# A six-block latent network on one core: the last self-attention gets q and k by block transposes on VectorE, with V projected last and its bias added on GpSimd

## The chip, the cores and the metric

The kernel runs on one core of one Trainium2 chip. The metric is the device time of one execution in microseconds (us). One execution is also recorded by the hardware profiler; its span runs from the first to the last instruction.

## What is computed

64 latent rows (2 batches of 32 rows, 512 wide) go through six residual blocks, each behind a layer norm: a quantised product with the context, a self-attention, an expert layer, a cross-attention to 512 context rows, a second self-attention, and a linear layer with a low-rank part. The change is in the second self-attention, apart from one count at the program's start:

```
def _L1_attn_ref(x, Wq, bq, Wk, bk, Wv, bv, Wo, bo):      # x: 2 x 32 x 512
    H, D = (32, 16)
    q = (x @ Wq.T + bq).reshape(B, S, H, D)
    k = (x @ Wk.T + bk).reshape(B, S, H, D)
    v = (x @ Wv.T + bv).reshape(B, S, H, D)
    scores = jnp.einsum('bshd,bsgd->bshg', q, k) * inv_sqrt_d
    scores = jnp.where(scores > THRESH, scores, -jnp.inf)
    attn = jax.nn.softmax(scores, axis=-1)
    out = jnp.einsum('bshg,bsgd->bshd', attn, v).reshape(B, S, Hd)
    return out @ Wo.T + bo
```

The attention runs over heads, not over rows: for each of the 64 rows there is one 32 by 32 score matrix (query head by key head) with a contraction over 16.

## The kernel before

Each engine has a program written out by hand, and semaphores tie them together; nothing reorders it. TensorE projects keys and values of the cross-attention from the context through the whole first two thirds of the program (`fill`, L335), woven between the blocks. Behind the cross-attention nothing of that is left: the last self-attention and the last linear layer are a chain of short steps in which one engine waits for another. In its gaps TensorE issues matmuls whose result nobody reads (`warm`, L350; counts in `WARM`). The kernel's start has such a stretch too: 14 of them ahead of the first `fill`.

The last self-attention, in order:

- `centre(4)` on VectorE (L731 to L736) centres the rows and TensorE turns them (`turn_xn`, L359); ScalarE copies the result to `xT` (L1070). The factor `rstd` of the norm is applied later, as a scale of the projections.
- TensorE projects q, then V, then k (`project`, L366, 16 matmuls each, in banks 0, 2 and 1 of PSUM). q and k lie in PSUM as 128 partitions x 256: partition 64h + row, free index head' x 16 + d, where the head is 16h + head'.
- VectorE makes `lq` (L951), both halves of `lv` (L955) and `lk` (L961) from PSUM, each with the scale and the bias in one instruction, and turns `lv` in blocks of 32 x 32 (L959).
- TensorE turns `lq` and `lk` to a layout with d (16) in the partitions: 8 + 8 transposes against the identity, two heads each (L629), into eight banks of PSUM. ScalarE and VectorE take turns in copying them to `qd` and `kd` (`copy_qk`: L1183 on ScalarE, L242 on VectorE, 9 parts in all).
- 64 score matmuls follow, 16 x 32 by 16 x 32, in two halves `f` (L637). VectorE subtracts the row maximum (L972, L973), ScalarE takes the exponential (L1186), VectorE applies the threshold and turns the blocks (L977, L979).
- GpSimd copies the turned V to `vg2` in four quarters (L1238). TensorE waits for all four (`vg2_ready`) and for the turned weights (`at_ready`), and multiplies (L648). VectorE divides (L983, L984), TensorE moves the heads (L659) and projects with Wo (L366, 16 matmuls).

One 1,416 KB transfer, `late`, carries the biases and the low-rank weights of the two last blocks.

Of the kernel before, what the change touches and what calls it, by code (L numbers as in the profile page):

```python
# [47 lines left out]

L_AG, L_BT, L_ROWS, L_QKB, L_N = 0, 272, 784, 2320, 2832

# [11 lines left out]

WARM = [("first", 14), ("norm4", 11), ("turn4", 3), ("soft2", 8), ("pv2", 1), ("lo", 3), ("move", 2), ("norm5", 11), ("turn5", 3), ("rank", 2)]
UNITS, TILES = 32, 8
# [23 lines left out]
sx_done pmax_ready pexp_done pn_ready ptx_psum ptx_ready ox_done otx_ready  # L88
lq_done lk_done lv_done lqk_sb lv_sb vg_ready vg2_ones vg2_ready qd_psum kd_psum qd_ready kd_ready ls_done ls_shift le_done
at_ready lo_done lo_ready of_psum of_ready ly_done  # L90
# [4 lines left out]
def build(nc, x_d, cst_d, fb_d, rw_d, ctx_d, kv_d, items_d, mask_d, late_d, l1w_d, out_d):  # L95
    with ExitStack() as ctx:
# [3 lines left out]
        s = {name: ctx.enter_context(nc.semaphore(name)) for name in SEMS}  # L100
# [10 lines left out]
        r1 = sb("r1", [P, FB_N])  # L111
        r2 = sb("r2", [P, 3072])
        x = sb("x", [T, D])
# [30 lines left out]
        late = lastw[:, 6:8, :].rearrange("p a n -> p (a n)")[:, 0:L_N]  # L144
# [25 lines left out]

        qd = r1[0:DK, 0:2048].rearrange("p (t n) -> p t n", n=NH)
        kd = r2[0:DK, 0:2048].rearrange("p (t n) -> p t n", n=NH)
        lq, lk = r1[:, 2048:2304], r1[:, 2304:2560]
        heads_out = r1[:, 0:256]
# [7 lines left out]
        SBANKS = (6, 0, 1)  # L182
        QPARTS = [(n, 8 * j, 8 * j + 8) for j, n in enumerate((3, 4, 5, 6))]
        KPARTS = [(7, 0, 8), (0, 8, 16), (1, 16, 24), (2, 24, 28), (3, 28, 32)]

# [7 lines left out]
        rstd2 = sc[:, 9:10]  # L193
# [41 lines left out]

        def copy_qk(copy, eng, first):

            for dst, parts, psum, ready in ((qd, QPARTS, "qd_psum", "qd_ready"), (kd, KPARTS, "kd_psum", "kd_ready")):
                for j in range(first, len(parts), 2):
                    n, h0, h1 = parts[j]  # L240
                    eng.wait_ge(s[psum], j + 1)
                    copy(dst[:, :, h0:h1], ps[0:DK, n, 0:T * (h1 - h0)].rearrange("p (n t) -> p t n", t=T))\  # L242
                        .then_inc(s[ready], 1)

# [66 lines left out]
        def _(pe):  # L311
# [34 lines left out]

            def warm(name, n, src=None):
                src = cst[:, 0:256].bitcast(BF16) if src is None else src
                for _ in range(dict(WARM)[name]):
                    pe.matmul(bank(n), src[:, 0:P], src, start=True, stop=True)  # L350

# [264 lines left out]
            pe.wait_ge(s["xT_ready"], 4)  # L616
            for n, i, done in ((0, 0, "lq_done"), (2, 2, "lv_done"), (1, 1, "lk_done")):
                pe.wait_ge(s[f"l1w_in{i}"], 16)
                project(n, xT, l1w[i]).then_inc(s[done], 1)

            for w, (src, parts, done) in enumerate(((lq, QPARTS, "qd_psum"), (lk, KPARTS, "kd_psum"))):
                pe.wait_ge(s["lqk_sb"], w + 1)
                if w == 1:
                    pe.wait_ge(s["lv_sb"], 1)
                for n, h0, h1 in parts:
                    if w == 1 and n == QPARTS[0][0]:
                        pe.wait_ge(s["qd_ready"], 4)
                    for j, hh in enumerate(range(h0 // 2, h1 // 2)):
                        mm = pe.transpose(ps[0:DK, n, P * j:P * j + P], src[:, DK * hh:DK * hh + DK], ident)  # L629
                    mm.then_inc(s[done], 1)  # L630
            pe.wait_ge(s["qd_ready"], 4)
            pe.wait_ge(s["kd_ready"], 5)
            for f in range(2):
                for tt in range(8):
                    for c in range(4):
                        t = 16 * c + 8 * f + tt
                        mm = pe.matmul(ps[S * c:S * c + S, 4 + f, NH * tt:NH * tt + NH], qd[:, t, :], kd[:, t, :],  # L637
                                       start=True, stop=True)
                mm.then_inc(s["ls_done"], 1)
            warm("soft2", 2)  # L640
            pe.wait_ge(s["vg2_ones"], 1)
            pe.wait_ge(s["vg2_ready"], 4)
            for f in range(2):
                pe.wait_ge(s["at_ready"], f + 1)
                for tt in range(8):
                    for c in range(4):
                        t = 8 * f + tt
                        mm = pe.matmul(ps[S * c:S * c + S, 6 + f, DV * tt:DV * tt + DV],  # L648
                                       at[NH * c:NH * c + NH, NH * t:NH * t + NH], vg2[NH * c:NH * c + NH, :, t],
                                       start=True, stop=True)  # L650
                mm.then_inc(s["lo_done"], 1)
                warm(("pv2", "lo")[f], 2)

# [33 lines left out]
        def _(dve):  # L687
            steps = [0]

            def link(ins):  # L690

                steps[0] += 1
                ins.then_inc(s["dve_step"], 1)
                dve.wait_ge(s["dve_step"], steps[0])
# [245 lines left out]
            for u in range(NU - 2, NU):  # L940
# [7 lines left out]
            qkb = late[:, L_QKB:L_QKB + 512]  # L948
            rows = late[0:T, L_ROWS:L_ROWS + 1536]
            dve.wait_ge(s["lq_done"], 1)  # L950
            dve.scalar_tensor_tensor(lq, ps[:, 0, 0:256], rstd2, qkb[:, 0:256], ALU.mult, ALU.add)\  # L951
               .then_inc(s["lqk_sb"], 1)
            dve.wait_ge(s["lv_done"], 1)
            for h in range(2):
                ins = dve.scalar_tensor_tensor(lv[:, 256 * h:256 * h + 256], halves(2)[h], rstd2[T * h:T * h + T, :],  # L955
                                               rows[:, 256 * h:256 * h + 256], ALU.mult, ALU.add)
            ins.then_inc(s["lv_sb"], 1)
            dve.wait_ge(s["lv_sb"], 1)
            dve.transpose(kn[0:T, 1, :], lv).then_inc(s["vg_ready"], 1)  # L959
            dve.wait_ge(s["lk_done"], 1)  # L960
            dve.scalar_tensor_tensor(lk, ps[:, 1, 0:256], rstd2, qkb[:, 256:512], ALU.mult, ALU.add)\  # L961
               .then_inc(s["lqk_sb"], 1)
            copy_qk(dve.tensor_copy, dve, 1)

            half = [P, 8, S]
            for f in range(2):
                cols = slice(256 * f, 256 * f + 256)
                lp3 = lp[:, cols].rearrange("p (g k) -> p g k", k=S)
                dve.wait_ge(s["ls_done"], f + 1)
                s3 = bank(4 + f)[:, 0:256].rearrange("p (g k) -> p g k", k=S)  # L970
                m = mx[:, 8 * f:8 * f + 8]
                link(dve.tensor_reduce(m, s3, AX_X, ALU.max))  # L972
                dve.tensor_tensor(lp3, s3, m.unsqueeze(2).to_broadcast(half), ALU.subtract).then_inc(s["ls_shift"], 1)  # L973
            for f in range(2):
                cols = slice(256 * f, 256 * f + 256)
                dve.wait_ge(s["le_done"], f + 1)
                link(dve.scalar_tensor_tensor(lp[:, cols], bank(4 + f)[:, 0:256], THRESH4, lp[:, cols],  # L977
                                              ALU.is_gt, ALU.mult))
                dve.transpose(at[:, cols], lp[:, cols]).then_inc(s["at_ready"], 1)  # L979
            for f in range(2):  # L980
# [5 lines left out]
                   .then_inc(s["lo_ready"], 1)  # L986
            link(dve.tensor_tensor(x[:, :], x[:, :], rows[:, 512:1024], ALU.add))
            dve.wait_ge(s["ly_done"], 1)
# [5 lines left out]
            dve.memset(before[:, 0:1], 0.0)  # L994
            link(dve.tensor_tensor(x[:, :], x[:, :], rows[:, 1024:1536], ALU.add))
            dve.wait_ge(s["xa_done"], 1)
# [26 lines left out]
        def _(act):  # L1023
# [174 lines left out]
        def _(pool):  # L1198
# [126 lines left out]
```

## Time and profile before

| | us |
|---|---|
| median of 3 runs | 253.98 (253.2 to 254.8) |
| the profiled execution, its time | 253.78 |
| the profiled execution, its span | 251.9 |

| engine | busy us | share of the span |
|---|---|---|
| TensorE, matmuls | 240.6 | 96% |
| VectorE | 112.6 | 45% |
| ScalarE | 107.7 | 43% |
| GpSimd | 31.0 | 12% |

The page's chain of work that ended last is TensorE for 74% of the span, VectorE for 11%, ScalarE for 5%. TensorE's share of busy time counts the matmuls of `warm` too, so a high share says little about a stretch that has them: there one has to look at what the next useful instruction waits for. Times in the rows below are microseconds from the span's start unless they are marked ns.

### The profile page before, as it was taken

The numbers are of one execution on the slowest core, as the hardware profiler recorded it, in microseconds if no ns is written. First come the engines' busy times: TensorE is split into PE (matmuls) and PEld (weight loads), VectorE is DVE, ScalarE is ACT, GpSimd is POOL, SyncE is SP. The second block draws the span as 40 slices with busy tenths as digits, with TensorE's granted clock in tenths as the row PEclk, the third lists the DMA queues.
The fourth block names the chain that finished last, engine by engine and source line by source line (L and its number), as shares of the span: only waits on it lengthen the run. The fifth ranks groups of instructions, "written<-read, shape, count | busy, mean of one in ns | idle before, by whom it ended". The sixth has DMA issues, their size and how long they took to land.

```text
span 251.9 us, 4437 instructions
## 1 busy us (share of the span) xinstructions
PE 240.6 (96%) x1753; PEld 158.7 (63%) x1753; DVE 112.6 (45%) x320; ACT 107.7 (43%) x290; POOL 31.0 (12%) x52
## 2 busy tenths in 40 slices
PE   8989989999997999999989999999999999999993
PEld 2768756777452666434868888757666667556451
DVE  2689634743747503243334210046444443336653
ACT  4678215537262412524798732246333343004100
POOL 1000000423020010431324310000000000012010
PEclk9999999999999999999999999999999999999998
DMA  6999949629699999799900001039984300000000
GB/s 191 309 405 425 414 170 363 290 68 425 211 339 392 428 423 411 256 407 425 425 29 0 0 4 42 0 116 418 433 293 166 142 1 3 0 4 0 5 3 21
DMA packets 9093, 53.25 MB, mean 211 GB/s; under 512 B 1200, under 2 KB 1456, under 8 KB 3184
## 3 DMA queue, kind: packets, MB, share of 16 engines
q1 hardware_dynamic: 9072, 52.97, 54.2%
q8 instruction: 14, 0.23, 0.4%
q14 instruction: 7, 0.06, 0.1%
HBM read 52.83 MB, written 0.13 MB: 210 GB/s over the span
## 4 chain that ended last, share of the span: by engine, by line
PE 74%; DVE 11%; ACT 5%; issue 3%; DMA 3%; SPq 1%; POOL 0%; DVEq 0%; ACTq 0%; POOLq 0%
PE ps L335 25%; PE ps L605 6%; PE ps L574 6%; PE ps L366 6%; PE ps L553 6%; PE ps L586 6%; PE ps L515 3%; DMA kT<-in_kv 3%; PE ps L596 3%; PE ps L344 3%; PE ps L350 2%; PE ps L465 1%; ACT ksq L1049 1%; PE ps L629 1%; SPq L267 1%
## 5 line engine op out<-in xcount | busy, mean ns | idle before, releaser
L335 PE MATMUL ps<-wsp,cts 128*128 128x512 f32 x384 | 96.7, 401 | 1.2 <-DVE wsp L714 1.0
L335 PEld LDWEIGHTS ps<-wsp,cts 128*128 128x128 f32 x384 | 70.1, 189 | 18.5 <-issue 2.7
L929 DVE CUSTOM_DVE_ANT_0 r<-ps,kn 128x512 f32<-128x512 f32 x16 | 11.1, 691 | 31.9 <-PE ps L586 31.9
L1171 ACT ACTIVATE r<-r,sc 128x512 f32<-128x512 f32 x16 | 11.6, 724 | 24.3 <-DVE sc L929 24.3
L704 DVE TENSOR_SCALAR kn<-kn,sc 128x128 f32<-128x128 f32 x64 | 13.9, 280 | 16.5 <-POOL sc L1208 16.5
L1212 POOL TENSOR_TENSOR sc<-sc 64x1 f32<-64x1 f32 x6 | 3.6, 608 | 127.4 <-DVE sc L733 88.0
L1049 ACT ACTIVATE ksq<-kn 128x128 f32<-128x128 f32 x64 | 19.0, 298 | 0.5
L1054 ACT ACTIVATE V<-ps 128x512 f32<-128x512 f32 x16 | 9.5, 596 | 19.6 <-PE ps L335 19.5
L605 PE MATMUL ps<-r,V 128*128 128x128 f32 x128 | 17.0, 277 | 0.1
L1208 POOL TENSOR_TENSOR sc<-sc 128x4 f32<-128x4 f32 x16 | 16.7, 1043 | 1.3
L586 PE MATMUL ps<-kT,r 128*128 128x512 f32 x32 | 16.8, 612 | 0.0
L605 PEld LDWEIGHTS ps<-r,V 128*128 128x128 f32 x128 | 15.5, 192 | 0.5 <-ACT r L1180 0.5
L574 PE MATMUL ps<-ring,lastw 128*64 128x256 f32 x128 | 15.4, 385 | 0.0
L465 PE MATMUL ps<-ring,xT 128*64 128x512 f32 x64 | 14.5, 596 | 0.0
L553 PE MATMUL ps<-ring,xT 128*64 128x512 f32 x64 | 14.4, 597 | 0.0
L1041 ACT ACTIVATE kn<-ps 128x512 f32<-128x512 f32 x16 | 9.5, 595 | 11.3 <-PE ps L335 11.3
L596 PEld LDWEIGHTS ps<-cst,r 128*128 128x128 f32 x64 | 7.8, 141 | 8.8 <-issue 5.3
L1032 ACT ACTIVATE kT<-ps 128x512 f32<-128x512 f32 x16 | 9.5, 591 | 7.5 <-PE ps L344 7.5
L1204 POOL TENSOR_SCALAR sc<-sc 128x4 f32<-128x4 f32 x16 | 3.9, 244 | 66.1 <-ACT ksq L1049 66.1
L1049 ACT ACTIVATION_READ_ACCUMULATOR ksq<-kn 128x1 f32 x64 | 12.0, 187 | 0.0
L574 PEld LDWEIGHTS ps<-ring,lastw 128*64 128x64 f32 x128 | 8.6, 136 | 4.4
L350 PE MATMUL ps<-cst 128*128 128x512 bf16 x44 | 11.1, 381 | 0.0
(201 smaller groups left out, 286.5 us busy)
## 6 DMA issues: line engine op xcount, KB each, us to landing
ring<-in_items SPq DMA_DIRECT2D x34, 1024.0 KB, 8.1
lastw<-in_l1w SPq DMA_DIRECT2D x5, 1024.0 KB, 10.3
kT<-in_kv SPq DMA_DIRECT2D x12, 256.0 KB, 6.1
V<-in_ctx SPq DMA_DIRECT2D x2, 1024.0 KB, 9.9
kT<-in_kv SPq DMA_DIRECT2D x2, 1024.0 KB, 11.0
lastw<-in_late SPq DMA_DIRECT2D x1, 1416.0 KB, 16.8
r<-in_fb SPq DMA_DIRECT2D x1, 1408.0 KB, 5.8
V<-in_kv SPq DMA_DIRECT2D x1, 1024.0 KB, 9.8
```

Of the source, the lines that this page charges most:

```text
L335: mm = pe.matmul(bank(u % 2), a, w, start=(kc == 0 and q == 0), stop=(kc == KC - 1 and q == 2))
L350: pe.matmul(bank(n), src[:, 0:P], src, start=True, stop=True)
L366: mm = pe.matmul(halves(n)[h], lhs[:, kc, :], w[:, kc, 256 * h:256 * h + 256], start=(start and kc == 0), stop=(stop and kc == KC - 1), sk ...
L465: mm = pe.matmul(ps[T * h:T * h + T, n, :], xT[:, 2 * a + k, :], w[:, k, h, :], start=(a == 0 and k == 0), stop=(a == 1 and k == 1))
L553: mm = pe.matmul(ps[T * h:T * h + T, (3, 4, 6, 7)[m], :], xT[:, 2 * a + k, :], w[:, k, h, :], start=(a == 0 and k == 0), stop=(a == 1 and ...
L574: mm = pe.matmul(halves(7)[h], otx[:, GH * g + j, :], w[:, j, 256 * h:256 * h + 256], start=(g == 0 and j == 0), stop=(g == KVH - 1 and j ...
L586: pe.matmul(bank(SBANKS[k % 3]), qTx[:, g, b, :], kT[:, g, b, :], start=True, stop=True).then_inc(s["sx_done"], 1)
L596: mm = pe.transpose(ps[:, (2, 5)[u % 2], P * j:P * j + P], pb[u % 3][:, P * j:P * j + P], ident)
L605: mm = pe.matmul(ps[:, 3 + u % 2, 0:P], V[:, g // 4, 4 * b + j, HD * (g % 4):HD * (g % 4) + HD], ptb[u % 2][:, P * j:P * j + P], start=(j ...
L704: ins = dve.tensor_scalar(cols, cols, rk[v % 2][:, g:g + 1], None, ALU.mult)
L1049: ins = act.activation(ksq[:, head], kn[:, k % 3, head], ACT.Square, scale=float(HD ** -0.5), accum_out=kms[k % 2][:, g:g + 1])
L1208: pool.tensor_tensor(rk[k % 2], kms[k % 2], nhalf, ALU.pow).then_inc(s["rk_ready"], 1)
```

## The change

In the last self-attention:

- TensorE projects q, k, V in this order, and its 32 transposes (as the trace counts them) are gone, with the nine copies behind them.
- `lq` and `lk` become rows of 16 heads x 32, of which 16 columns are filled. One VectorE block transpose of 128 x 512 each brings d to the partitions; `qd` and `kd` now stand in partitions 32b + d (b: batch, and 64 more for the upper 16 heads). A copy brings the upper heads beside the lower ones: for q one on ScalarE, for k one half on ScalarE and one on VectorE.
- The score matmuls read partitions 0 to 15 or 32 to 47, by batch.
- `lv` is made by ScalarE (two instructions, scale without bias). VectorE's transpose of it stands between the two halves of the score work. GpSimd's four copies become four additions of the bias of V.

Besides: `late` is 1,168 KB; `warm` behind the scores has 10 matmuls in place of 8; at the program's start 60 matmuls 119 columns wide stand in place of 14 of 512.

```diff
-WARM = [("first", 14), ("norm4", 11), ("turn4", 3), ("soft2", 8), ...
+WARM = [("first", 60), ("norm4", 11), ("turn4", 3), ("soft2", 10), ...
-            warm("first", 7, kn[:, 0, 0:256].bitcast(BF16))
+            warm("first", 7, kn[:, 0, 0:256].bitcast(BF16), 119)
...
+        def side(x3, h, t0=0, t1=S):
+            return x3[T * h:T * h + T, t0:t1].rearrange("p t (n i) -> p t n i", i=2)
...
-            for n, i, done in ((0, 0, "lq_done"), (2, 2, "lv_done"), (1, 1, "lk_done")):
+            for n, i, done in ((0, 0, "lq_done"), (1, 1, "lk_done"), (2, 2, "lv_done")):
...
-            for w, (src, parts, done) in enumerate(((lq, QPARTS, "qd_psum"), (lk, KPARTS, "kd_psum"))):
-                pe.wait_ge(s["lqk_sb"], w + 1)
...
-                        mm = pe.transpose(ps[0:DK, n, P * j:P * j + P], src[:, DK * hh:DK * hh + DK], ident)
-                    mm.then_inc(s[done], 1)
-            pe.wait_ge(s["qd_ready"], 4)
-            pe.wait_ge(s["kd_ready"], 5)
+            pe.wait_ge(s["qd_ready"], 1)
+            pe.wait_ge(s["kd_ready"], 2)
...
+                        rows, t = slice(S * (c // 2), S * (c // 2) + DK), 16 * (c % 2) + 8 * f + tt
+                        mm = pe.matmul(ps[S * c:S * c + S, 4 + f, NH * tt:NH * tt + NH], qd[rows, t, :], kd[rows, t, :],
...
# VectorE
+            for n, (done, src, dst) in enumerate((("lq_done", lq, qd), ("lk_done", lk, kd))):
+                dve.wait_ge(s[done], 1)
+                link(dve.scalar_tensor_tensor(src[:, :, 0:DK], ps[:, n, 0:256].rearrange("p (n d) -> p n d", d=DK), rstd2,
+                                              qkb[:, 256 * n:256 * n + 256].rearrange("p (n d) -> p n d", d=DK),
+                                              ALU.mult, ALU.add))
+                dve.transpose(dst.rearrange("p t (n i) -> p i n t", i=2)[:, 0], src).then_inc(s["lqk_turned"], 1)
+            dve.wait_ge(s["lqk_turned"], 2)
+            dve.tensor_copy(side(kd, 0, 16)[:, :, :, 1], side(kd, 1, 16)[:, :, :, 0]).then_inc(s["kd_ready"], 1)
...
+                if f == 0:
+                    dve.wait_ge(s["lv_sb"], 2)
+                    dve.transpose(kn[0:T, 1, :], lv).then_inc(s["vg_ready"], 1)
# ScalarE
-            copy_qk(lambda out, src: act.activation(out, src, ACT.Copy), act, 0)
+            act.wait_ge(s["lqk_turned"], 1)
+            act.activation(side(qd, 0)[:, :, :, 1], side(qd, 1)[:, :, :, 0], ACT.Copy).then_inc(s["qd_ready"], 1)
+            act.wait_ge(s["lqk_turned"], 2)
+            act.activation(side(kd, 0, 0, 16)[:, :, :, 1], side(kd, 1, 0, 16)[:, :, :, 0], ACT.Copy).then_inc(s["kd_ready"], 1)
+            act.wait_ge(s["lv_done"], 1)
+            for h in range(2):
+                act.activation(lv[:, 256 * h:256 * h + 256], halves(2)[h], ACT.Copy, scale=rstd2[T * h:T * h + T, :])\
+                   .then_inc(s["lv_sb"], 1)
# GpSimd
-                pool.tensor_copy(vg2[S * c:S * c + S, 0:DK, :], vg[S * tb:S * tb + S, :, 16 * th:16 * th + 16])\
+                pool.tensor_tensor(vg2[S * c:S * c + S, 0:DK, :], vg[S * tb:S * tb + S, :, 16 * th:16 * th + 16],
+                                   late[S * tb:S * tb + S, L_BV:L_BV + DK].unsqueeze(2).to_broadcast([S, DK, 16]), ALU.add)\
```

The order of VectorE's instructions in this block, from the projection of q to the second half of the scores, before (r holds `lq`, `lk`, `qd`, `kd` and the exponentials, kn holds V, ps is PSUM):

```order
198 L951 SCALAR_TENSOR_TENSOR r<-ps,sc,lastw 128x256
199 L955 SCALAR_TENSOR_TENSOR kn<-ps,sc,lastw 64x256 x2
200 L959 STREAM_TRANSPOSE kn<-kn 64x512
201 L961 SCALAR_TENSOR_TENSOR r<-ps,sc,lastw 128x256
202 L242 COPY r<-ps 16x64x8 x3
203 L242 COPY r<-ps 16x64x4
204 L972 TENSOR_REDUCE sc<-ps 128x8
205 L973 TENSOR_TENSOR r<-ps,sc 128x256
206 L972 TENSOR_REDUCE sc<-ps 128x8
207 L973 TENSOR_TENSOR r<-ps,sc 128x256
```

and with the change:

```order
198 L935 SCALAR_TENSOR_TENSOR r<-ps,sc,lastw 128x16x16
199 L938 STREAM_TRANSPOSE r<-r 128x16x32
200 L935 SCALAR_TENSOR_TENSOR r<-ps,sc,lastw 128x16x16
201 L938 STREAM_TRANSPOSE r<-r 128x16x32
202 L940 COPY r<-r 64x256
203 L950 TENSOR_REDUCE sc<-ps 128x8
204 L951 TENSOR_TENSOR r<-ps,sc 128x256
205 L954 STREAM_TRANSPOSE kn<-kn 64x512
206 L950 TENSOR_REDUCE sc<-ps 128x8
207 L951 TENSOR_TENSOR r<-ps,sc 128x256
```

V's two instructions leave VectorE, and its transpose moves from ahead of k to between the halves of the scores. The same place on ScalarE, with what each waits for, before:

```order
155 L1070 ACTIVATE xT<-ps 128x256 [waits xnT_psum]
156 L1183 ACTIVATE r<-ps 16x64x8 [waits qd_psum] x2
157 L1183 ACTIVATE r<-ps 16x64x8 [waits kd_psum] x2
158 L1183 ACTIVATE r<-ps 16x64x4 [waits kd_psum]
159 L1186 ACTIVATE r<-r 128x256 [waits ls_shift] x2
```

and with the change:

```order
155 L1051 ACTIVATE xT<-ps 128x256 [waits xnT_psum]
156 L1165 ACTIVATE r<-r 64x512 [waits lqk_turned]
157 L1167 ACTIVATE r<-r 64x256 [waits lqk_turned]
158 L1170 ACTIVATE kn<-ps,sc 64x256 [waits lv_done]
159 L1170 ACTIVATE kn<-ps,sc 64x256
160 L1174 ACTIVATE r<-r 128x256 [waits ls_shift] x2
```

Five copies out of PSUM become two within SBUF and two for V. On GpSimd the four quarters of V stand at the same place and change their kind, before:

```order
46 L1233 MEMSET kn 128x16
47 L1238 COPY kn<-kn 32x256 [waits vg_ready,vg2_ones]
48 L1238 COPY kn<-kn 32x256 x3
```

and with the change:

```order
46 L1221 MEMSET kn 128x16
47 L1226 TENSOR_TENSOR kn<-kn,lastw 32x256 [waits vg_ready,vg2_ones]
48 L1226 TENSOR_TENSOR kn<-kn,lastw 32x256 x3
```

They read two operands each where they read one.

## Rows read from the trace of the kernel before

**Rows 1.** Chain that ended last: start us, us on it, engine, line
```profile
222.19 5.33 PE ps L366 x48
227.52 3.17 PE ps L629 x28
```

**Rows 2.** Timeline 222 to 232: start us, us, engine, line, operation [idle before]
```profile
224.21 0.48 DVE L951 SCALAR_TENSOR_TENSOR r<-ps,sc,lastw 128x256 f32<-128x256 f32 x1 [2.69 <-PE ps L366]
225.84 0.98 DVE L955 SCALAR_TENSOR_TENSOR kn<-ps,sc,lastw 64x256 f32<-64x256 f32 x2 [1.15 <-PE ps L366]
226.85 0.70 DVE L959 STREAM_TRANSPOSE kn<-kn 64x512 f32<-64x512 f32 x1
...
227.45 3.66 PE L629 MATMUL ps<-cst,r 128*16 128x128 f32 x32
227.59 0.48 DVE L961 SCALAR_TENSOR_TENSOR r<-ps,sc,lastw 128x256 f32<-128x256 f32 x1
227.70 1.75 POOL L1238 COPY kn<-kn 32x256 f32<-32x256 f32 x4 [6.30 <-DVE kn L959]
...
230.71 0.85 ACT L1183 ACTIVATE r<-ps 16x512 f32<-16x512 f32 x2 [0.29 <-PE ps L629]
231.70 1.30 PE L637 MATMUL ps<-r 16*32 16x32 f32 x128 [0.59 <-ACT r L1183]
232.49 0.42 DVE L972 TENSOR_REDUCE sc<-ps 128x8 f32<-128x256 f32 x1 [1.15 <-PE ps L637]
```

**Rows 3.** Timeline from the scores to the product with V
```profile
232.94 1.90 PE L350 MATMUL ps<-cst 128*128 128x512 bf16 x8
232.95 0.42 DVE L973 TENSOR_TENSOR r<-ps,sc 128x256 f32<-128x256 f32 x1
233.29 0.41 DVE L972 TENSOR_REDUCE sc<-ps 128x8 f32<-128x256 f32 x1
...
234.53 0.45 DVE L979 STREAM_TRANSPOSE r<-r 128x256 f32<-128x256 f32 x1
...
235.12 0.73 PE L648 MATMUL ps<-kn,r 32*32 32x17 f32 x64 [0.28 <-DVE r L979]
```

**Rows 4.** Groups by line and form: engine, operation, count | busy us, mean ns
```profile
L1070 ACT ACTIVATE xT<-ps 128x256 f32<-128x256 f32 x5 | 1.9, 382 | 13.3 <-PE ps L359 13.3
L740 DVE TENSOR_TENSOR x<-ps,x 64x256 f32<-64x256 f32 x4 | 1.7, 417 | 19.8 <-PE ps L528 10.8 <-PE ps L366 5.7 <-PE ps L574 3.3
L810 DVE STREAM_TRANSPOSE r<-r 128x512 f32<-128x512 f32 x1 | 0.7, 711 | 0.0
```

**Rows 5.** The same view, GpSimd
```profile
L1212 POOL TENSOR_TENSOR sc<-sc 64x1 f32<-64x1 f32 x6 | 3.6, 608 | 127.4 <-DVE sc L733 88.0 <-DVE sc L721 39.4
L1238 POOL COPY kn<-kn 32x256 f32<-32x256 f32 x4 | 1.6, 392 | 6.5 <-DVE kn L959 6.3
L1214 POOL MEMSET r<- 128x1024 f32 x1 | 1.0, 952 | 0.3 <-POOLq L1314 0.3
```

**Rows 6.** Timeline of TensorE at the program's start
```profile
1.18 6.14 PE L350 MATMUL ps<-kn 128*128 128x512 bf16 x14 [1.18 <-DVE kn L745]
6.78 3.29 PE L335 MATMUL ps<-wsp,cts 128*128 128x512 f32 x12
10.29 5.76 PE L335 MATMUL ps<-wsp,cts 128*128 128x512 f32 x24 [0.22 <-DVE cts L714]
16.97 0.29 PE L382 MATMUL ps<-r 64*128 64x64 bf16 x4 [0.93 <-DVE r L765]
```

**Rows 7.** The same start, the last weight load of the 14
```profile
6.28 0.15 PEld L350 LDWEIGHTS ps<-kn 128*128 128x128 bf16 x1 [0.27 <-issue]
```

**Rows 8.** Windows of TensorE: from:to us, length, busy us (instructions), granted clock
```profile
77.50:79.00 1.50, 0.04 (x2) 1.00 1.02 421
...
248.50:249.00 0.50, 0.00 (x0) 1.00 0.00 0
...
249.50:250.00 0.50, 0.00 (x0) 0.53 0.00 0
```

More of the change, by code:

```diff
@@ L47 @@
 FB_EB, FB_SB, FB_SB3, FB_N = 0, 2048, 2304, 2816
-L_AG, L_BT, L_ROWS, L_QKB, L_N = 0, 272, 784, 2320, 2832
+L_AG, L_BT, L_BV, L_ROWS, L_QKB, L_N = 0, 272, 784, 800, 1824, 2336
 SLOT = 2048
@@ L60 @@
         ("ln2", 9), ("ln2b", 1), ("route", 0), ("ffn1", 2), ("ffn2", 0), ("ffn3", 3), ("ffn4", 2), ("ln3", 5), ("ln3b", 1), ("q0", 5), ("rest", 51), ("last", 4)]
-WARM = [("first", 14), ("norm4", 11), ("turn4", 3), ("soft2", 8), ("pv2", 1), ("lo", 3), ("move", 2), ("norm5", 11), ("turn5", 3), ("rank", 2)]
+WARM = [("first", 60), ("norm4", 11), ("turn4", 3), ("soft2", 10), ("pv2", 1), ("lo", 3), ("move", 2), ("norm5", 11), ("turn5", 3), ("rank", 2)]
 UNITS, TILES = 32, 8
@@ L169, in build @@
         ptb = [r2[:, 1536 + 512 * i:2048 + 512 * i] for i in range(2)]
-        qd = r1[0:DK, 0:2048].rearrange("p (t n) -> p t n", n=NH)
-        kd = r2[0:DK, 0:2048].rearrange("p (t n) -> p t n", n=NH)
-        lq, lk = r1[:, 2048:2304], r1[:, 2304:2560]
+        qd = r1[:, 0:1024].rearrange("p (t n) -> p t n", n=NH)
+        kd = r2[:, 0:1024].rearrange("p (t n) -> p t n", n=NH)
+        lq, lk = (r1[:, 1024 + 512 * i:1536 + 512 * i].rearrange("p (n e) -> p n e", e=32) for i in range(2))
         heads_out = r1[:, 0:256]
@@ L234, in kms_q @@
             return sc[:, 112 + 4 * m:116 + 4 * m]
[L236 to L243, printed above, removed]
+        def side(x3, h, t0=0, t1=S):
+            return x3[T * h:T * h + T, t0:t1].rearrange("p t (n i) -> p t n i", i=2)
         def wait_low(eng, i):
@@ L345, in fill, with warm @@
                         mm.then_inc(s["kT_psum"], 1)
-            def warm(name, n, src=None):
+            def warm(name, n, src=None, width=512):
                 src = cst[:, 0:256].bitcast(BF16) if src is None else src
                 for _ in range(dict(WARM)[name]):
-                    pe.matmul(bank(n), src[:, 0:P], src, start=True, stop=True)
+                    pe.matmul(bank(n)[:, 0:width], src[:, 0:P], src[:, 0:width], start=True, stop=True)
             def item(i):
@@ L635, in _ @@
                     for c in range(4):
-                        t = 16 * c + 8 * f + tt
-                        mm = pe.matmul(ps[S * c:S * c + S, 4 + f, NH * tt:NH * tt + NH], qd[:, t, :], kd[:, t, :],
+                        rows, t = slice(S * (c // 2), S * (c // 2) + DK), 16 * (c % 2) + 8 * f + tt
+                        mm = pe.matmul(ps[S * c:S * c + S, 4 + f, NH * tt:NH * tt + NH], qd[rows, t, :], kd[rows, t, :],
                                        start=True, stop=True)
                 mm.then_inc(s["ls_done"], 1)
-            warm("soft2", 2)
+            warm("soft2", 3)
             pe.wait_ge(s["vg2_ones"], 1)
@@ L651, in _ @@
                 mm.then_inc(s["lo_done"], 1)
-                warm(("pv2", "lo")[f], 2)
+                warm(("pv2", "lo")[f], 3)
             pe.wait_ge(s["lo_ready"], 2)
@@ L948, in _ @@
             qkb = late[:, L_QKB:L_QKB + 512]
[L949 to L963, printed above, removed]
+            rows = late[0:T, L_ROWS:L_ROWS + 1024]
+            for n, (done, src, dst) in enumerate((("lq_done", lq, qd), ("lk_done", lk, kd))):
[6 more added lines that the diff above has]
+            dve.tensor_copy(side(kd, 0, 16)[:, :, :, 1], side(kd, 1, 16)[:, :, :, 0]).then_inc(s["kd_ready"], 1)
             half = [P, 8, S]
@@ L986, in _ @@
                    .then_inc(s["lo_ready"], 1)
-            link(dve.tensor_tensor(x[:, :], x[:, :], rows[:, 512:1024], ALU.add))
+            link(dve.tensor_tensor(x[:, :], x[:, :], rows[:, 0:512], ALU.add))
             dve.wait_ge(s["ly_done"], 1)
@@ L994, in _ @@
             dve.memset(before[:, 0:1], 0.0)
-            link(dve.tensor_tensor(x[:, :], x[:, :], rows[:, 1024:1536], ALU.add))
+            link(dve.tensor_tensor(x[:, :], x[:, :], rows[:, 512:1024], ALU.add))
             dve.wait_ge(s["xa_done"], 1)
@@ L1311 @@
     qkb = np.concatenate([np.repeat(i[f"L1_attn_b{n}"].reshape(2, 256), T, axis=0) for n in "qk"], axis=1)
-    late_d = np.concatenate([ag, bt, rep(by_d(i["L1_attn_bv"])), rep(i["L1_attn_bo"]), rep(i["L1_ffn_b"]), qkb], axis=1)
+    bv = np.tile(by_d(i["L1_attn_bv"]).reshape(DK, NH).T, (P // NH, 1))
+    late_d = np.concatenate([ag, bt, bv, rep(i["L1_attn_bo"]), rep(i["L1_ffn_b"]), qkb], axis=1)
     nc = _bacc.Bacc("TRN2", target_bir_lowering=False, num_devices=1)
```

10 lines of the change are left out of this document (1 added, 9 removed).

## The prediction

> **What bounds the kernel now.** I read first the chain of work that ended last, in order of time, to see in which of the changed steps the end of the program hangs. Its steps in the last self-attention are the projections of q, V and k (5.33 us) and directly behind them TensorE's own transposes of q and k (3.17 us) [rows 1]. So the removed work is on the path. Then the timeline from 222 to 236, for what each useful instruction waits for. TensorE begins the scores at 231.70, 0.14 behind the last copy of k on ScalarE, which ran from 230.71 to 231.56 [rows 2]. It begins the product with V at 235.12, right behind VectorE's first turned weights (to 234.98) [rows 3]. GpSimd's copies of V were done at 229.45 [rows 2], 5.7 us before they are needed: V is far off the path before. Behind 235.12 the program is one chain of hand-overs that the change leaves alone, so the sum is: by how much earlier can TensorE begin the product with V?
>
> **q and k, step by step.** VectorE takes q at 224.21 for 0.48 [rows 2], to 224.69. A block transpose of the same size, 128 x 512, took 711 ns elsewhere in the trace [rows 4]. One VectorE step that needs the last one's result starts 0.04 behind it (232.49 + 0.42 to 232.95 [rows 2, 3]); so the transpose of q runs from 224.73 to 225.44. k is now projected second. The consumer of the second projection started at 225.84 [rows 2]; 0.48 and 0.04 and 0.71 give a turned k at 227.07. Its two side copies, 64 x 256 each, run at once on two engines. The nearest rows are 382 ns on ScalarE and 417 ns on VectorE for 256 elements of a partition [rows 4]; both read PSUM, the new ones SBUF, and I take them over: done at 227.53. The copy of q, one 64 x 512 on ScalarE, has from 225.5 to 227.1 and is free; without that cover it would cost its own length, bounded by 0.6 to 0.7. With the same 0.14 the scores start at 227.67. V's projection ends where k's did, near 227.45 [rows 2], so it costs only what it did. The scores begin **4.03 us earlier**.
>
> The scores themselves: 128 matmul records in 1.30 us [rows 2], 10 ns each. They now read two groups of rows in place of one. The product with V reads four groups and took 0.73 us for 64 records [rows 3], 11 ns each; so I cost this at nothing, with 0.2 us either way.
>
> **V, step by step.** This is where the gain is given back. Once V's projection is in (the third consumer started at 227.59 [rows 2]), ScalarE makes both halves of V, 0.38 each: 228.4. VectorE begins the first maximum 0.79 us behind the start of the scores (231.70 to 232.49 [rows 2]), at 228.46, and ends the subtraction (232.95 + 0.42 before [rows 3]) at 229.34. Then comes V's transpose, 0.70 [rows 2], to 230.04. Behind it on VectorE wait the second half's maximum and subtraction and the threshold work of the first half. The second maximum started before 0.08 ahead of the subtraction's recorded end [rows 3], so this path is late by about 0.66 and would let the product start at 235.12 - 4.03 + 0.66 = 231.75.
>
> GpSimd starts 0.15 behind V's transpose (227.55 to 227.70 [rows 2]), at 230.19. TensorE needs all four of its results. The copies took 1.75 us in all [rows 2], 0.44 each. Before, the trace has no addition of two operands of this size on GpSimd, so I bound it. Below: as cheap as the copy, 4 x 0.44 = 1.75. A memset of 1024 elements took 952 ns [rows 5], 0.93 ns per element, so 256 elements are 0.24 of the copy's 0.44 and 0.20 is fixed. If the second operand is read one element at a time behind the first, an addition is 0.68. Above: the two-operand instruction on a single element took 608 ns [rows 5], with a power in it; if all of that were fixed cost, an addition would be 0.61 + 0.48 = 1.09, four of them 4.36. I take **0.75 each, 3.0 us**, near 0.68, since the power belongs to the 608 ns and not to an addition. They end at 233.19, and with 0.14 of hand-over the product with V starts at 233.33, **1.79 us earlier** than 235.12. VectorE's 231.75 and the turned weights of the second half lie under that.
>
> The Trainium skill (GPSIMD Engine Reference, 3.1 Elementwise — side-by-side cycle accounting) gives a two-input add about 2.6 cycles an element, because both reads share one port, and measured 4497 ns at 2048 elements. As an estimate from that page, 256 elements are 0.56 us, and with the fixed 0.20 an addition is 0.76; the sum by it would be the same 252 us. No run here shows it yet.
>
> **The other edits.** `late` is 248 KB smaller, and no transfer stands on the chain in this stretch: nothing. Ten matmuls in place of eight behind the scores: 8 took 1.90 [rows 3], so they end near 228.97 + 2.4 = 231.4, before 233.33: nothing. Were GpSimd quick (232.08, below), they would still fit.
>
> The start: 14 matmuls of 512 columns came every 0.43 us, so the last one was through near 7.1, and the first useful one began at 6.78 [rows 6]. A column costs 0.83 ns there, so 119 columns are 0.099 us, and 60 of them 5.95, as before 5.97. TensorE next waits 0.22 at 10.29 and 0.93 at 16.97, both for VectorE [rows 6]. So up to 1.1 us of delay is hidden and an earlier start wins nothing: nothing.
>
> **Sum.** 253.78 (the profiled execution) - 1.79 = 251.99. The median of the runs shown lies 0.20 above that execution, so the forecast for the median is 252.2.
>
> **The rivals.**
>
> *GpSimd is quick.* At 0.44 each the additions end at 231.94 and the product starts at 232.08: 3.04 earlier, 250.9. For it: nothing else in the stretch holds the product before 231.75. Against: a second operand. Chance 0.2.
>
> *The wide transposes are slow.* Each of the new ones writes single elements 128 bytes apart in place of a row. If that halves the rate (no row shows such a write), each takes 1.42. Then q's ends at 226.15, k's at 228.13, the scores start at 228.73 and the product at 233.33 + 1.06 = 234.39: 0.73 earlier, 253.2. Together with GpSimd at 1.09 each it becomes 235.75, 0.6 later than before. For it: the stride. Against: the copies of k before read PSUM with a stride of 64 elements, and ScalarE's last two (512 and 256 elements) took 0.85 together [rows 2], 1.1 ns per element, less than the 1.5 of its plain 256 [rows 4]. Chance of this, or of GpSimd near its upper bound (234.69, a gain of 0.4): 0.16.
>
> The rule behind that rival is in the Trainium skill (SBUF — State Buffer, Door 1: The DMA port swizzle): memory lines are 16 bytes, and each access that crosses to a new line pays. By that rule the wide transposes would be slow, and the time 253.2; no run here shows it yet.
>
> *The start gets longer.* A weight load at the start is recorded with 0.15 us [rows 7], more than the 0.099 of 119 columns. If the loads set the pace, 60 take 9.0 us, and the first useful matmul begins at 10.2. 36 of them at 0.24 (24 in 5.76 [rows 6]) end at 18.8 in place of 16.05, and the 0.93 us of cover at 16.97 is gone: 1.8 us later, so 253.8 with the rest of the forecast. Against: at 512 columns the loads hide fully. Chance 0.08.
>
> *The clock falls (slower).* From 231.4 to 233.3 TensorE has nothing to do, 1.9 us, where it had 0.28 in this place [rows 3]. It kept the full clock (2.4 GHz) through 1.5 us of idle at 77.5, but after its last matmul, over before 248.5, it was at half (1.2 GHz) from about 249.5 [rows 8]. If it falls here, the work behind 233.3 runs at the lower level: the matmuls of 512 columns take 0.43 in place of 0.24, the 22 of them behind the product (1, 3, 2, 11, 3 and 2) lose up to 4, of which I count about a third as on the path, and the two projections of 16 (a third of the 48 of 5.33 us [rows 1], 1.8 each) lose 1.8 each. About 5 us: 257. It decides from the idle time at which the clock goes, which lies above 1.5. Chance 0.06.
>
> **How the numbers follow.** The forecast (GpSimd between 0.6 and 1.0 each) has 0.5 and its own range is 251.5 to 252.9. With the quick GpSimd at 250.9 and the slow transposes at 253.2 and the longer start at 253.8, the range 250.9 to 254.0 leaves out the fallen clock, the combined worst case and some of the quickest. A measurement of this kernel can tell about 1% from no change, 2.5 us: below 251.4 lies the quick GpSimd and the edge of the forecast, 0.24; above 256.5 the fallen clock and little else, 0.07; between them 0.69.
>
> **What would show it.** In the profile after: L359's third projection (V) ends near 227.5; the block transposes at L938 take 0.71 and not 1.4; the scores (L620) start near 227.7; GpSimd's L1226 starts near 230.2 and takes 0.75 each; TensorE's L631 starts near 233.3 and waits for GpSimd, not for VectorE; the first useful matmul still begins near 6.8; the granted clock stays at 1.00 to 248. The prediction is wrong if L631 still waits for VectorE (then GpSimd is quick and the gain about 3), if the scores do not start 4 us earlier, or if any row before 220 moves by more than 0.3.

## The result, and the profile after

| | median us | lowest to highest | runs |
|---|---|---|---|
| before | 253.94 | 253.2 to 255.32 | 20 |
| with the change | 253.05 | 251.17 to 254.07 | 20 |

The ratio is 0.9959 with a 95% interval of 0.9945 to 0.9973: 0.4% faster, inside the range of 250.9 to 254.0 and half as far from the old time as forecast. The profiled execution of the changed kernel took 253.90 us (span 252.1), a little longer than the profiled one of before. It is therefore not read by its length but stretch by stretch. One execution of a later kernel (the start as before, 255.69 us) was over 1.5% above the fastest of its kind; it counts as slow and is left out of every number below.

The timeline of the changed kernel from the projections to the product with V answers to [rows 2] and [rows 3]:

```profile
222.94 5.40 PE L359 MATMUL ps<-lastw,xT 128*64 128x256 f32 x48
225.04 0.48 DVE L935 SCALAR_TENSOR_TENSOR r<-ps,sc,lastw 128x256 f32<-128x256 f32 x1 [2.69 <-PE ps L359]
225.56 1.06 DVE L938 STREAM_TRANSPOSE r<-r 128x512 f32<-128x512 f32 x1
...
227.19 1.05 DVE L938 STREAM_TRANSPOSE r<-r 128x512 f32<-128x512 f32 x1
228.28 0.43 ACT L1167 ACTIVATE r<-r 64x256 f32<-64x256 f32 x1 [0.92 <-DVE r L938]
...
228.73 0.96 ACT L1170 ACTIVATE kn<-ps,sc 64x256 f32<-64x256 f32 x2
...
228.85 1.30 PE L620 MATMUL ps<-r 16*32 16x32 f32 x128 [0.50 <-ACT r L1167]
...
230.44 0.69 DVE L954 STREAM_TRANSPOSE kn<-kn 64x512 f32<-64x512 f32 x1
...
231.28 2.67 POOL L1226 TENSOR_TENSOR kn<-kn,lastw 32x256 f32<-32x256 f32 x4 [9.05 <-DVE kn L954]
...
234.04 0.73 PE L631 MATMUL ps<-kn,r 32*32 32x17 f32 x64 [1.63 <-POOL kn L1226]
```

The reader should see three things. The whole block begins later than before: VectorE takes q (its first step on the projection of q) at 225.04, where it was 224.21. From that moment on, the product with V begins 9.00 us later, where it was 10.91 (235.12 - 224.21). So the changed part itself won 1.91 us. And TensorE's idle time ahead of the product is 1.63 us, ended by GpSimd.

Behind the product nothing was changed, and yet the way from its start to VectorE's last step is 14.52 us (234.04 to 248.56), where it was 13.32 (235.12 to 248.44): 1.20 lost. The windows of TensorE with their granted clock (the number behind the count of instructions) show why:

```profile
235.00:235.50 0.50, 0.47 (x56) 1.00 0.16 33
235.50:236.00 0.50, 0.27 (x30) 0.62 0.00 0
236.00:236.50 0.50, 0.40 (x1) 0.50 0.00 0
...
238.50:239.00 0.50, 0.50 (x5) 0.50 0.00 0
239.00:239.50 0.50, 0.50 (x8) 0.96 0.16 33
```

From about 235.6 to 239.0 the clock is at half (1.2 GHz). In this stretch lie the step that moves the heads, the cover around it and the beginning of the projection with Wo:

```profile
236.10 1.06 PE L343 MATMUL ps<-cst 128*128 128x512 bf16 x2 [0.33 <-issue]
...
238.51 2.19 PE L359 MATMUL ps<-lastw 128*64 128x256 f32 x16
```

The account of the two profiled executions closes: +0.83 at the start, -1.91 in the changed part, +1.20 behind it, together +0.12, and their times are 253.78 and 253.90.

The mean granted clock is recorded for each execution. In 12 of the 20 of the changed kernel it is 0.993 or less, and their median is 253.14; in the other 8 it is 0.998 or more, and their median is 252.14. So the clock falls in more than half of the executions. It costs about 1.0 us when it does by these two medians, and 1.20 in the profiled execution. No execution of the kernel before, among the 63 whose clock was recorded beside the later runs, was below 0.995.

### The profile page after: what moved, and what is told of

Its sections match the earlier page's. It is cut to its first block, busy times and chain, and to the rows that moved or that the text cites. A ratio compares the mean times of both kernels' runs of the same rounds, so it can differ in the third digit from the quotient of the medians.

```text
span 252.1 us, 4459 instructions
## 1 busy us (share of the span) xinstructions
PE 238.1 (94%) x1764; PEld 159.7 (63%) x1769; DVE 111.5 (44%) x317; ACT 107.1 (42%) x289; POOL 31.9 (13%) x52
## 4 chain that ended last, share of the span: by engine, by line
PE 72%; DVE 12%; ACT 5%; issue 4%; DMA 3%; POOL 1%; SPq 1%; DVEq 0%; ACTq 0%; POOLq 0%
PE ps L328 25%; PE ps L598 6%; PE ps L567 6%; PE ps L546 6%; PE ps L579 6%; PE ps L359 5%; DMA kT<-in_kv 3%; PE ps L508 3%; PE ps L589 3%; PE ps L343 3%; PE ps L337 3%; PE ps L458 1%; ACT ksq L1030 1%; SPq L260 1%; POOL kn L1226 1%
```

## The experiments

Each kernel is compared with the kernel before on the same chip. The chips differ from group to group (the kernel before took 253.56 on one and 253.94 on another), so two kernels of the table are compared by their ratios and not by their medians. "Idle" is TensorE's idle time just ahead of the product with V in its profile, and "low" counts the executions with a mean clock of 0.993 or less.

| kernel | median us | before us | ratio (95%) | idle us | low |
|---|---|---|---|---|---|
| changed | 253.05 | 253.94 | 0.9959 (0.9945 to 0.9973) | 1.63 | 12 of 20 |
| 17 matmuls as cover | 252.11 | 253.56 | 0.9936 (0.9914 to 0.9958) | none | 0 of 8 |
| start as before | 252.74 | 253.56 | 0.9953 (0.9932 to 0.9975) | 1.63 | 4 of 9 |
| GpSimd copies | 251.19 | 253.56 | 0.9898 (0.9877 to 0.9919) | 0.69 | 0 of 6 |
| contiguous writes | 252.44 | 253.56 | 0.9961 (0.9942 to 0.9979) | 1.30 | 7 of 12 |
| 4 matmuls as cover | 254.29 | 253.72 | 1.0032 (1.0010 to 1.0054) | 2.92 | 10 of 10 |
| V's transpose first | 251.53 | 253.72 | 0.9915 (0.9892 to 0.9938) | 0.93 | 0 of 6 |
| V's transpose first, 13 as cover | 251.40 | 253.72 | 0.9899 (0.9877 to 0.9921) | 0.29 | 0 of 6 |

**The clock: the idle time filled.**

```diff
-("soft2", 10)
+("soft2", 17)
```

> One edit to the changed kernel: 17 matmuls in place of 10 in the stretch between the scores and the product with V (they fill the 1.6 us in which TensorE waits for GpSimd). Theory 1, the clock: the changed kernel loses about 1.2 us behind the product with V because the granted clock is at half from 235.7 to 239.0; without the idle time the clock stays at full level, the stretch from the product's start to the last VectorE step is as long as before the change (13.4 us, from 235.12 to 248.5), and the median falls by 0.8 to 1.2 us to about 252. Theory 2, the start: the lost time is that of the program's start alone (0.8 us in the profile); then this kernel is as the changed one, 253.0 within 0.3.

The median is 252.11, and the clock stayed up in all eight executions. Its timeline behind the product:

```profile
233.16 0.73 PE L631 MATMUL ps<-kn,r 32*32 32x17 f32 x64
...
236.68 1.95 PE L359 MATMUL ps<-lastw 128*64 128x256 f32 x16
```

From the product to the projection with Wo it is 3.52 us, as before the change (235.12 to 238.64), where the changed kernel took 4.47 (234.04 to 238.51). From the product to VectorE's last step it is 13.31 us (233.16 to 246.47), as before the change (13.32): what the fallen clock had cost is back. The program up to this place is that of the changed kernel, and yet its q was taken at 224.15, not 225.04, so the later start of the profiled execution belongs to that execution and not to the program. By the ratios the cover is worth 0.6 us (0.9936 against 0.9959), and these two intervals overlap; it is the count of low executions (0 of 8 against 12 of 20) and the 3.52 us that show what it does. About 1.0 us in 12 of 20 executions is 0.6 on average, so the numbers fit.

**The start undone.**

```diff
-("first", 60) ... .bitcast(BF16), 119)
+("first", 14) ... .bitcast(BF16))
```

> One edit to the changed kernel: the 14 matmuls of 512 columns at the start as before the change, in place of the 60 of 119 columns. Theory 2, the start: the later landing of the second piece of weights (its ScalarE step began at 7.13 in place of 6.20) comes with the 60 matmuls; then TensorE's second stretch of projections starts at 10.3 again and the median falls by 0.8 us to about 252.2. Rival: the landing of that piece varies from one execution to the next; then the median stays at 253.0 within 0.3.

0.9953 against 0.9959: in the changed kernel the start's edit makes no difference that these intervals could show (about 0.6 us). The first pieces of weights land at other times from one execution to the next, whichever start there is: TensorE waited for the second piece 1.82 us in this kernel's profile, 0.93 in that with 17 matmuls as cover and 0.56 in that of the changed kernel. Their q was taken at 224.34, 224.15 and 225.04. The longest wait does not go with the latest q, so it is not this wait alone that makes the +0.83; two executions with the same program up to this place lie 0.89 apart, and what sets that is not shown.

**GpSimd's addition replaced by a copy.**

```diff
-pool.tensor_tensor(vg2[...], vg[...], late[..., L_BV:L_BV + DK]..., ALU.add)
+pool.tensor_copy(vg2[...], vg[...])
```

> One edit to the changed kernel: GpSimd copies the four quarters of V as before the change in place of adding the bias (the bias of V is left out of the computation). If GpSimd's four additions (0.67 us each) are what the product with V waits for, they take 0.44 each, the product starts 0.9 us sooner behind V's transpose, TensorE's idle time falls from 1.6 to 0.7 us and with it, if the clock theory holds, the drop of the clock goes too: 0.9 + up to 1.2, so 251 to 252.2. If the product waits for VectorE in truth, nothing moves: 253.0.

This kernel leaves out the bias of V, so it shows only what the additions cost.

```profile
231.26 1.74 POOL L1226 COPY kn<-kn 32x256 f32<-32x256 f32 x4 [9.04 <-DVE kn L954]
...
233.10 0.73 PE L631 MATMUL ps<-kn,r 32*32 32x17 f32 x64 [0.69 <-POOL kn L1226]
```

The product begins 8.07 us behind q (225.03) and not 9.00: the 0.93 us that four copies are shorter than four additions. With the idle time at 0.69 the clock never fell. By the ratios the gain over the changed kernel is 1.5 us (0.9898 against 0.9959): the 0.93, and the 0.6 that the fallen clock costs on average. GpSimd's additions were what the product waited for.

**The scattered writes of the wide transposes.**

```diff
-qd = r1[:, 0:1024].rearrange("p (t n) -> p t n", n=NH)
+qd = r1[:, 0:1024].rearrange("p (n t) -> p t n", n=NH)
```

(the same for `kd`)

> One edit to the changed kernel: q and k are laid out so that the wide block transposes write runs of 32 contiguous elements in place of single elements 128 bytes apart; the score matmuls then read with that stride instead. Theory: the 1.06 us of a wide transpose (0.71 was expected) is the price of the scattered write; here it is 0.71, and the scores start 0.7 us sooner against the end of the projection of q, if the side copies cost the same; the score matmuls may pay (1.3 us now). Rival: the width of the rows with their unused columns, or the reading, costs the time; then the transposes stay at 1.06. Median 252.3 if the matmuls don't pay, 253 or more if they do.

The groups by line of this kernel, and then of the changed one:

```profile
L620 PE MATMUL ps<-r 16*32 16x32 f32 x128 | 2.0, 224 | 0.4 <-ACT r L1167 0.4
L938 DVE STREAM_TRANSPOSE r<-r 128x512 f32<-128x512 f32 x2 | 1.4, 712 | 0.1
L1165 ACT ACTIVATE r<-r 64x512 f32<-64x512 f32 x1 | 1.1, 1115 | 3.6 <-DVE r L938 3.6
L1167 ACT ACTIVATE r<-r 64x256 f32<-64x256 f32 x1 | 0.6, 639 | 0.5 <-DVE r L938 0.5
```

```profile
L938 DVE STREAM_TRANSPOSE r<-r 128x512 f32<-128x512 f32 x2 | 2.1, 1056 | 0.1
L620 PE MATMUL ps<-r 16*32 16x32 f32 x128 | 1.3, 193 | 0.5 <-ACT r L1167 0.5
L1165 ACT ACTIVATE r<-r 64x512 f32<-64x512 f32 x1 | 0.7, 705 | 4.0 <-DVE r L938 4.0
L1167 ACT ACTIVATE r<-r 64x256 f32<-64x256 f32 x1 | 0.4, 429 | 0.9 <-DVE r L938 0.9
```

With contiguous writes a wide transpose takes 712 ns, exactly what [rows 4] has for that size, and 1056 with single elements 128 bytes apart. But whoever reads across that layout pays in turn: ScalarE's side copies 1115 and 639 ns for 705 and 429, and the 64 score matmuls 2.03 us in place of 1.30. The scores begin 3.68 us behind q, only 0.13 sooner and not 0.7 as expected. Of the 0.35 won on q nothing is left, since VectorE now waits for k's projection and takes k 1.63 us behind q, as in the changed kernel; and the slower side copies take part of the rest:

```profile
226.36 0.48 DVE L935 SCALAR_TENSOR_TENSOR r<-ps,sc,lastw 128x256 f32<-128x256 f32 x1 [0.40 <-PE ps L359]
```

The first maximum begins 4.86 us behind q in place of 4.60, and the product 9.27 in place of 9.00 (224.73 to 234.00). By these stretches the scattered write is the cheaper of the two; the ratios, 0.9961 and 0.9959, do not tell them apart.

**V's place on VectorE.**

```diff
+            dve.wait_ge(s["lv_sb"], 2)
+            dve.transpose(kn[0:T, 1, :], lv).then_inc(s["vg_ready"], 1)
             for f in range(2):
...
-                if f == 0:
-                    dve.wait_ge(s["lv_sb"], 2)
-                    dve.transpose(kn[0:T, 1, :], lv).then_inc(s["vg_ready"], 1)
```

> One edit to the changed kernel: VectorE's transpose of V stands ahead of the first half of the scores' maximum in place of behind it. GpSimd's four additions (2.67 us) set when the product with V starts; they begin 0.75 us sooner, the product follows 2.9 us behind V's transpose, TensorE's idle time falls from 1.6 to about 0.9 us, the clock stays up in all executions. 252.1 (the changed kernel with its clock kept) less 0.7: 251.4. Rival: VectorE's first turned weights, now 0.7 later against the scores, become what the product waits for: then 252.1 or more, and the trace names VectorE at TensorE's wait.

251.53. The product begins 8.34 us behind q (224.40 to 232.74) in place of 9.00, 0.66 sooner, and TensorE's wait still names GpSimd:

```profile
232.74 0.73 PE L631 MATMUL ps<-kn,r 32*32 32x17 f32 x64 [0.93 <-POOL kn L1225]
```

With three more matmuls as cover:

> The edit of the run before, and 13 matmuls in place of 10 ahead of the product with V. If 0.9 us of idle time is short enough for the clock, this is as that one, 251.4 within 0.3; if the clock still falls there in some executions, this is faster by their share of 1.0 us.

251.40, the same within the scatter: 0.93 us of idle time was short enough. This version, with a ratio of 0.9899, is faster than both kernels: its interval ends below that of the changed one.

**The idle time made longer.**

```diff
-("soft2", 10)
+("soft2", 4)
```

> One edit to the changed kernel: 4 matmuls in place of 10 ahead of the product with V, so TensorE is idle 3.0 us there in place of 1.6. Clock theory: the clock falls in all executions and not in 12 of 20, some of the time already before the product, and the median rises from 253.0 to 253.3 to 254.5. If idle time there has nothing to do with the clock, the share of executions with a mean clock of 0.993 or less stays near 12 of 20 and the median at 253.0.

All ten executions are low (0.986 at most), and the median is 254.29, slower than before the change. The clock falls while TensorE is still idle, and the product itself takes 1.05 us:

```profile
228.67 1.04 PE L343 MATMUL ps<-cst 128*128 128x512 bf16 x4
232.63 1.05 PE L631 MATMUL ps<-kn,r 32*32 32x17 f32 x64 [2.92 <-POOL kn L1226]
```

```profile
230.00:230.50 0.50, 0.00 (x0) 0.57 0.00 0
...
240.00:240.50 0.50, 0.50 (x6) 0.69 0.00 0
```

The four matmuls end at 229.71, and the clock is at half from about 230.1, after 0.4 us of idle time. With 0.93 us of idle time behind ten matmuls it had stayed up. So the length of this one idle time does not decide: what TensorE did before it counts too, and here that was the scores and only four long matmuls. The clock comes back at about 240.3. From the product to VectorE's last step it is 16.26 us (232.63 to 248.89) for 13.32, so a clock that is at half through the whole way costs 2.94 us.

**V in its old place**, q and k by block transposes as in the change:

```diff
-for n, i, done in ((0, 0, "lq_done"), (1, 1, "lk_done"), (2, 2, "lv_done")):
+for n, i, done in ((0, 0, "lq_done"), (2, 2, "lv_done"), (1, 1, "lk_done")):
...
+                if n == 0:
+                    dve.wait_ge(s["lv_done"], 1)
+                    for h in range(2):
+                        ins = dve.tensor_scalar(lv[:, 256 * h:256 * h + 256], halves(2)[h], rstd2[T * h:T * h + T, :],
+                                                None, ALU.mult)
...
+                    dve.transpose(kn[0:T, 1, :], lv).then_inc(s["vg_ready"], 1)
```

> The changed kernel with V in its old place: projected between q and k, scaled and turned by VectorE between them, the bias still added by GpSimd. V's work is then early and GpSimd's additions end about 3 us before the product; but VectorE makes k 2.0 us later, the scores start 1.6 us later, and the first turned weights are there 2.7 us behind the first maximum. The product starts at about the same time as in the changed kernel (8.0 us behind the first consumer of q's projection, where it was 9.0), TensorE is idle less than 0.7 us, and the clock stays up in all executions: 251.5 to 252.2. Rival: the order q, k, V is worth its trouble; then this is 252.8 or more.

253.70 against 253.97, a ratio of 1.0002 (0.9981 to 1.0022): the theory was wrong and its rival right. GpSimd is done early, as expected, but VectorE turns q, V and k one after the other while TensorE has run out of projections:

```profile
230.95 1.30 PE L620 MATMUL ps<-r 16*32 16x32 f32 x128 [2.46 <-DVE r L948]
...
232.51 3.69 PE L343 MATMUL ps<-cst 128*128 128x512 bf16 x9 [0.26 <-issue]
```

TensorE is idle 2.46 us ahead of the scores, and the clock fell in 11 of 12 executions, in the profile at 232.3, right behind the scores. The matmuls of `warm` ran at half rate, and they stood in front of the product: the turned weights were there at 234.22, the product began at 236.13, 10.95 us behind q (225.18). What was to keep the clock up held the product back. The run shows that the old place of V costs the gain in this kernel, by way of idle time that V's projection no longer covers. It does not show that the order as such is worth that much: with the turned weights at 234.22 and the 0.14 us of hand-over that [rows 3] has, the product could have begun 9.2 us behind q (an estimate), against 9.00 in the changed kernel. This order with cover ahead of the scores was not run.

**The start's edit alone, in the kernel before.**

```diff
-warm("first", 7, kn[:, 0, 0:256].bitcast(BF16))            # 14 x 512
+warm("first", 7, kn[:, 0, 0:256].bitcast(BF16), 119)       # 60 x 119
```

> One edit to the kernel before: the 60 matmuls of 119 columns at the start in place of the 14 of 512. If this part alone costs or wins time at the start, the ratio to the kernel before is away from 1 by 0.3% or more (the profile of the changed kernel lost 0.8 us there). If the landing of the second piece of weights varies by itself, the ratio is 1.000 within 0.2%.

255.39 against 253.72, a ratio of 1.0068 (1.0049 to 1.0087): 1.7 us slower (the six executions took 254.85 to 255.83), and for the most part not at the start. Of the 1.73 us between the profiled executions, 0.25 stand ahead of the block (q at 224.46), 0.14 in the product with V, and 1.34 about 230 us behind the edit, from the step that moves the heads to the projection with Wo (2.45 us for 1.11):

```profile
237.92 0.43 PE L659 MATMUL ps<-r,cst 32*32 32x64 f32 x17
239.41 0.43 PE L659 MATMUL ps<-r,cst 32*32 32x64 f32 x15 [1.06 <-issue]
```

"issue" means that the profile shows nothing that was waited for. What the windows show is a short transfer about 1.5 us ahead of it, in a stretch without any transfer of the program:

```profile
236.75:237.00 0.25, 0.25 (x52) 1.00 0.30 66
```

The kernel before has such a transfer at 236.8 too, without a gap behind it; so the transfer alone is not what costs. The profile's page lists 14 transfers of instructions with 0.23 MB in all on one queue, 16 KB each. TensorE has 3,598 recorded instructions here. If all 14 are TensorE's, that is about 64 bytes each and a transfer per 256, an estimate. The theory is that the 46 more matmuls and their 46 weight loads move the places of the program from which on the instructions of a new transfer are needed. Two runs test it:

> The kernel before with 37 matmuls of 193 columns at the start (as many columns as 14 of 512 or 60 of 119). With 60 it took 255.4 us, and its trace has a gap of 1.06 us within the matmuls that move the heads (after 17 of 32 records) that no engine's work explains, 1.6 us behind a short transfer of 16 KB of instructions. Theory: TensorE ran out of fetched instructions there, since 92 more instructions at the start (46 weight loads and 46 matmuls) moved the points at which it refills; with 37 they lie 46 instructions later in the program, behind the short matmuls, and the ratio to the kernel before is 1.000 within 0.2%. Rival: narrow matmuls at the start cost time by themselves; then this kernel is slower by a good part of 0.7%.

> The kernel before with 52 matmuls of 137 columns at the start: 16 instructions fewer ahead of the end than with 60. Instruction theory: the gap moves with the count of instructions, to 8 pairs later, after record 25 of the 32 of the step that moves the heads, or is gone. Rival: the gap belongs to the step or to its data; then it stays after record 17, or lies in another place that has nothing to do with the count.

With 37 matmuls the ratio is 0.9994 (0.9980 to 1.0008). With 52 there is only the one profiled execution (256.02 us). The gap is there, in the place that was foretold, behind record 25:

```profile
238.13 0.46 PE L659 MATMUL ps<-r,cst 32*32 32x64 f32 x25
239.96 0.40 PE L659 MATMUL ps<-r,cst 32*32 32x64 f32 x7 [1.37 <-issue]
```

16 instructions fewer ahead of it, and the gap lies 8 pairs of weight load and matmul later. It goes with a count of instructions, and neither with the step nor with the narrow matmuls. The gaps end 2.6 and 2.3 us behind the short transfers (at 236.8 and 237.7). That TensorE runs out of instructions there is the reading that fits; the records do not show the fetch itself as a wait.

## Why the prediction was right, and where it was wrong

- *q and k, the transposes at 0.71 us each.* Wrong in size: they took 1.06 and 1.05. The place between the likeliest value and the rival's 1.42 is the measured price of the scattered write. The Trainium skill (SBUF — State Buffer, Door 1: The DMA port swizzle) says that an access that crosses to a new 16-byte line pays; the trace agrees that it pays, 1056 ns for 712, and not with twice the time, which was this prediction's own upper bound. The first 0.35 was hidden behind the wait for k's projection, so only the second one cost; the run with contiguous writes shows that wait again, 0.40 us.
- *The side copies at 0.38 and 0.42, the scores 4.03 us earlier.* The copies took 0.43 and 0.29. The scores began 3.81 us behind q where they had been 7.49: 3.68 earlier. The difference is the 0.35 above.
- *The scores and their two row groups at no cost.* Right: 1.30 us in both.
- *V on ScalarE, hidden.* Right: done at 229.69, wanted at 230.44.
- *GpSimd's additions at 0.75 each, 3.0 in all.* 2.67 measured, 0.67 each: the value of 0.68 for a second operand read one element at a time behind the first was the better one. The estimate of 0.76 from the Trainium skill (GPSIMD Engine Reference, 3.1 Elementwise — side-by-side cycle accounting) is 0.09 above the measurement.
- *The product 1.79 us earlier, waiting for GpSimd.* Right: 1.91, with the transposes' 0.35 against it, GpSimd's 0.33 for it and 0.14 for it in smaller steps between, and the run with copies shows the wait.
- *The ten matmuls and the idle time behind them cost nothing.* This is the step that failed. The prediction wrote that the clock decides from an idle time "which lies above 1.5" and gave the fall a chance of 0.06. It fell in 12 of 20 executions with 1.63 us of idle time. Its price was mis-sized too: 5 us were forecast and about 1.0 measured, because the clock came back within 3.4 us and only the heads' step and the beginning of the projection with Wo lay in that stretch. Even where it was at half through the whole way (4 matmuls as cover) it cost 2.94 us, with 1.15 for the projection with Wo (3.10 for 1.95) where 1.8 had been counted. The idle 1.5 us at 77.5 was a poor witness: it stood between long matmuls, and this one between steps of 16 x 32 and 32 x 17, with ten long matmuls ahead of it.
- *The start at nothing.* Right in the changed kernel (0.9953 against 0.9959), and incomplete as an argument: it priced the matmuls' time and the weight loads, and not that more instructions at one end of the program can open a gap at the other. In the kernel before, the same edit costs 0.7%.

With the clock up, the changed kernel's median is 252.14, for a forecast of 252.2. The two mis-sized prices inside it cancelled, 0.35 against 0.33, so that agreement says less than it seems to. The median of all 20 executions, 253.05, lies above the forecast's own range of 251.5 to 252.9. It is inside the stated range only because that range was drawn wide for the slow transposes and the longer start. What moved it up was the fallen clock, which had been left out of the range. That the time came out inside is in this part luck. Of the signs that the prediction named, the idle time ended by GpSimd and the first useful matmul (7.03) came out as told. The transposes and the clock did not, the scores were 0.3 us short of the 4 us, and the rows ahead of the block moved by 0.8 us in the profiled execution and not by 0.3 at most.

## What to carry to other kernels

When work leaves TensorE in a chain of short steps, look at the idle time that it leaves, not only at who is waited for: here filling 1.6 us with matmuls that nobody reads was worth about 1.0 us in each execution whose clock would have fallen, as much as the whole difference between adding and copying on GpSimd (0.93), and 0.6 on average. The filling has a price where it can stand in front of the useful work, as in the run with V in its old place. And when an edit in one place makes a distant place slower, compare the distant place's "issue" gaps and count the instructions between. Compare kernels by their ratios to one common kernel on the same chip: here the medians of two chips would have made 1.9 us of a gain of 1.5.

## What the hardware showed that was not expected

- TensorE's clock fell in 0 of 26 executions with an idle time of 0.93 us or less ahead of the product (17 matmuls as cover, V's transpose first with 10 and with 13, and GpSimd's copies), in 7 of 12 at 1.30, in 16 of 29 at 1.63 and in 10 of 10 at 2.92. In the changed kernel's profile it fell 1.6 us behind the end of the idle time (234.04 to about 235.6), among busy records of small matmuls; with V in its old place it fell 1.4 us behind an idle time of 2.46, right behind the scores; and with four matmuls as cover it fell after only 0.4 us of the idle time (229.71 to about 230.1). So the idle time does not decide alone. What share the small matmuls around it have, no run here separates.
- A block transpose of 128 x 512 that writes single elements 128 bytes apart takes 1056 ns, contiguous 712; ScalarE reading and writing across such a layout takes 1115 for 705 (64 x 512).
- An addition of two 32 x 256 operands on GpSimd takes 0.67 us, a copy 0.44.
- 92 instructions more, about 230 us earlier, put a gap of 1.06 us into a run of short matmuls; 16 instructions fewer moved it by 8 pairs (to a gap of 1.37 us, in the one execution), and with 46 fewer the profile has none.
